# Expert output rows scaled by their gate, with the first-norm row added, before they are stored; the sum at the end on one engine

**Profiler page.** How to read it: one execution, slowest core, us unless ns; L and a number is a source line. 1 busy time by engine, 2 the same in 40 slices (tenths; PEclk the granted TensorE clock), 3 DMA queues, 4 the chain that set the end, 5 groups by cost and what they waited for, 6 DMA issues and landing times.

```text
span 844.8 us, 17815 instructions
## 1 busy us (share of the span) xinstructions
PE 704.0 (83%) x5146; PEld 336.8 (40%) x5147; DVE 546.5 (65%) x1195; ACT 530.1 (63%) x701; POOL 488.0 (58%) x382
## 2 busy tenths in 40 slices
PE   5687998999999999999999985824699998999600
PEld 2321222222222222222222213713598888888600
DVE  5686876788878878888788506879234333443276
ACT  5523887888889888898888776712333433343315
POOL 4473564465575655756657707016677777777662
PEclk9756999999999999999999997855799999999955
DMA  5444664332323323233232212400111211113254
GB/s 200 155 165 151 188 202 120 89 76 75 78 70 85 79 75 80 66 86 82 72 79 73 52 33 87 125 7 0 41 52 51 53 50 53 50 53 50 44 174 125
DMA packets 56181, 72.70 MB, mean 86 GB/s; under 512 B 14004, under 2 KB 37044, under 8 KB 55764
## 3 DMA queue, kind: packets, MB, share of 16 engines
q1 hardware_dynamic: 50228, 60.48, 25.2%
q0 software_dynamic: 5056, 10.36, 4.8%
q10 hardware_dynamic: 864, 1.45, 0.5%
HBM read 36.77 MB, written 18.45 MB: 65 GB/s over the span
## 4 chain that ended last, share of the span: by engine, by line
PE 68%; DVE 11%; DMA 7%; SPq 5%; ACT 4%; POOL 3%; issue 3%; ACTq 0%; DVEq 0%; POOLq 0%
PE bank L503 14%; PE bank L494 14%; PE bank L486 13%; PE bank L640 12%; PE bank L653 7%; DMA arena<-m_parts 2%; DVE wgate L1262 2%; PE bank L429 2%; DVE arena L1191 2%; SPq L267 1%; SPq L288 1%; DMA v_all<-first_norm,arena 1%; SPq L269 1%; ACT arena L787 1%; PE bank L625 1%
## 5 line engine op out<-in xcount | busy, mean ns | idle before, releaser
L1019 DVE TENSOR_REDUCE neg_max<-bank 128x1 f32<-128x512 f32 x512 | 330.0, 686 | 86.5 <-PE bank L421 85.4
L757 ACT ACTIVATE arena<-bank 128x1024 f32<-128x1024 f32 x256 | 260.7, 1023 | 68.3 <-PE bank L494 56.2
L421 PE MATMUL bank<-arena 48*128 48x512 bf16 x512 | 168.6, 401 | 3.8 <-DVE neg_max L1019 3.1
L868 POOL TENSOR_TENSOR l_buf<-e_buf,l_buf 128x1024 f32<-128x1024 f32 x32 | 75.3, 2354 | 154.3 <-ACT e_buf L715 154.3
L503 PE MATMUL bank<-arena 50*128 50x512 bf16 x512 | 155.4, 384 | 0.0
L494 PE MATMUL bank<-mask,fold 128*64 128x512 f16 x1024 | 137.9, 388 | 8.8 <-DMA arena<-m_parts 8.0
L486 PE MATMUL bank<-arena,v_cur 128*9 128x512 f32 x1024 | 133.9, 595 | 0.1
L1231 DVE SCALAR_TENSOR_TENSOR mask<-bank,mask 128x512 f32<-128x512 f32 x78 | 53.9, 691 | 113.6 <-ACT mask L820 113.6
L640 PE MATMUL bank<-e_buf,arena 128*128 128x256 f16 x936 | 117.0, 276 | 9.8 <-DVE mask L1231 6.1
L640 PEld LDWEIGHTS bank<-e_buf,arena 128*128 x936 | 91.2, 99 | 24.1 <-issue 13.2
L820 ACT ACTIVATE mask<-bank 128x512 f32<-128x512 f32 x78 | 46.6, 597 | 86.0 <-PE bank L640 86.0
(11 more groups left out here) (178 smaller groups left out, 717.5 us busy)
## 6 DMA issues: line engine op xcount, KB each, us to landing
mask<-arena SPq DMA_DIRECT2D x128, 128.0 KB, 2.3
arena<-qk_parts SPq DMA_DIRECT2D x60, 96.0 KB
wup<-expert_rows SPq DMA_DIRECT2D x16, 256.0 KB, 3.2
arena<-qk_parts SPq DMA_DIRECT2D x60, 64.0 KB
qk_parts<-arena SPq DMA_DIRECT2D x4, 768.0 KB, 4.3
qk_parts<-wup SPq DMA_DIRECT2D x4, 768.0 KB, 6.4
head_outputs<-o_sb SPq DMA_DIRECT2D x128, 18.0 KB
arena<-qk_parts SPq DMA_DIRECT2D x68, 32.0 KB
```

Source lines behind the costliest of these rows:

```text
L421: mm(sm[c % 2], qs[r][0:MROW, b * L + c * P:b * L + (c + 1) * P], ks[r][0:MROW, b * L:(b + 1) * L], start=True, stop=True).then_inc(S["sm_ ...
L757: A(probs[kc][:, half * 1024:(half + 1) * 1024], st[half][:], ACT.Exp, scale=TPMS).then_inc(S["exp_done"], 1)
L868: nc.gpsimd.tensor_tensor(l_buf[:], e_buf[par][:], l_buf[:], ALU.subtract).then_inc(S["mask_sub"], 1)
L1019: V.tensor_reduce(neg_max[:, r, c16:c16 + 1], sm[c16 % 2], AX.X, ALU.max, negate=True).then_inc(S["sm_done"], 1)
```

**Old kernel.**

| | before |
|---|---|
| time, median of 3 runs (lowest to highest) | 843.65 us (842.54 to 843.92) |
| the profiled execution: its own time, its span | 846.59 us, 844.8 us |
| busy PE, DVE, ACT, POOL (share of the span) | 83%, 65%, 63%, 58% |
| first gather issued, first expert transpose | 591.88 us, 598.52 us |
| last output product ends, last scatter issued | 797.7 us, 800.6 us |
| in the window 640 to 660 us: busy PE, DVE, ACT, POOL | 19.16, 7.98, 7.80, 15.28 us |
| in the window 815 to 820 us: busy PE, DVE, ACT, POOL | 0, 4.86, 1.35, 3.01 us |

**Reference program.**

```python
x = _layernorm(x + attention(x))            # first norm, eps 1e-5
logits = xf @ wg.T + bg                      # xf: 4096 x 128
vals, idx = jax.lax.top_k(logits, 2)
weights = softmax(masked)                    # zero but for the two chosen experts
for e in range(8):
    g = xf @ Wgate[e].T                      # 512 hidden
    u = xf @ Wup[e].T
    h = g * jax.nn.sigmoid(g) * u
    out = out + h @ Wdown[e].T * weights[:, e:e + 1]
x = _layernorm(x + out)                      # second norm
```

**Modification.**

- In the expert loop DVE, not ACT, takes the output rows out of PSUM: times the row's gate, plus the row's first-norm values (of the gathered tile), in one operation for each 128 rows. The gates are doubled, and so the sum of a token's two rows is twice the value that is normed; the epsilon of the second norm is four times as large.
- The gates of both choices are stored behind each first-norm row in DRAM (rows of 130 values instead of 128, stored as 4,096 pieces of 8 bytes), so that a gather of 130 values brings them; three small DVE operations per tile pick the right one. The rings of gathered and of output tiles have eight places instead of four, and one pass of the loop is eight tiles.
- In the tail SP issues the loads of the first choices and ACT those of the second, all at once; DVE adds a whole group of 512 columns in one operation; POOL has no work, and the sum and the norm are done in place.

```diff
 RING = 4
-XR = 4
+XR = 8
 TW = 2 * P
...
 AHEAD = 4
+XW = H + 2
 EW = (NE - 1) * HID + P
...
         o_dram = dram("head_outputs", (NH, HD + 1, T))
-        x1_dram = dram("first_norm", (T, H))
+        x1_dram = dram("first_norm", (T, XW))
         y_dram = dram("expert_rows", (2 * T + EB * P, H))
...
         RC += 2 * EB
-        place, tile_of, gatew = (arena[:, RC + 2 * NT * k:RC + 2 * NT * (k + 1)] for k in range(3))
+        place, tile_of, gates = (arena[:, RC + 2 * NT * k:RC + 2 * NT * (k + 1)] for k in range(3))
+        gatew = gates.rearrange("p (t s) -> p t s", s=2)
         pos_i, pos_m, pos_d = (arena[:, RC + 2 * NT * k:RC + 2 * NT * (k + 1)].bitcast(I32) for k in range(3, 6))
         RC += 12 * NT
-        gidx, sidx = ([arena[:, RC + 8 * k + 2 * i:RC + 8 * k + 2 * i + 2].bitcast(I32) for i in range(XR)]
+        gidx, sidx = ([arena[:, RC + 2 * XR * k + 2 * i:RC + 2 * XR * k + 2 * i + 2].bitcast(I32) for i in range(XR)]
                       for k in range(2))
...
         cmp = spare[:, 11 * 256:11 * 256 + ET * NE].rearrange("p (t e) -> p t e", e=NE)
-        xs = [[spare[:, 3400 + H * (2 * i + n):3400 + H * (2 * i + n + 1)] for n in range(2)] for i in range(XR)]
+        xs = [arena[:, 4096 + 2 * XW * i:4096 + 2 * XW * (i + 1)].rearrange("p (n c) -> p n c", n=2) for i in range(XR)]
         v_cur = [sb(f"v_cur{i}", [P, NT, HD + 1]) for i in range(2)]
...
         den, rden = e_buf[0][:, 0, :], e_buf[0][:, 1, :]
-        l_flat = l_buf[:].rearrange("p i t -> p (i t)")
-        yo = [l_flat[:, TW * i:TW * (i + 1)] for i in range(XR)]
+        yo = [w[:].rearrange("p i t -> p (i t)")[:, TW * i:TW * (i + 1)] for w in (l_buf, e_buf[0]) for i in range(4)]
...
-        z_all = tok_tiles(wgate[:])
-        yg = [[tok_tiles(wup[:, YT * H * (2 * i + s):YT * H * (2 * i + s + 1)]) for s in range(2)] for i in range(4)]
+        yg = [[tok_tiles(w[:, YT * H * i:YT * H * (i + 1)]) for w in (wup, wdown)] for i in range(NT // YT)]
         wqkvo = sb("wqkvo", [P, 4, H])
...
         edp = sb("edp", [P, NT])
+        bias3 = sb("bias3", [P, 1])
+        which = sb("which", [P, EB, 2])
+        whichr = sb("whichr", [P, XR, 2, 2])
+        picked = sb("picked", [P, XR, 2, 2])
+        rowgate = sb("rowgate", [P, XR, 2])
...
             sp.dma_start(rconst, a["c_route"]).then_inc(S["route_loaded"], 16)
             for b in range(0, B, 2):
                 sp.wait_ge(S["x1_ready"], 4 * b + 8)
-                sp.dma_start(x1_dram[b * L:(b + 2) * L, :].rearrange("(t p) c -> p t c", p=P),
+                sp.dma_start(x1_dram[b * L:(b + 2) * L, 0:H].rearrange("(t p) c -> p t c", p=P),
                              x1[:, 4 * b:4 * b + 8, :]).then_inc(S["x1_stored"], 16)
+            sp.wait_ge(S["gates_ready"], 1)
+            sp.dma_start(x1_dram[:, H:].rearrange("(t p) c -> p t c", p=P), gatew).then_inc(S["gates_stored"], 16)
             for r in range(XR):
                 sp.wait_ge(s2["y_scattered"][r], 32 * ((ET - 1 - r) // XR + 1))
             for k in range(NT // YT):
-                wait(sp, S["z_ready"], k - 3)
-                for s in range(2):
-                    at = s * T + k * YT * P
-                    sp.dma_start(yg[k % 4][s], y_dram[at:at + YT * P, :].rearrange("(t p) c -> p t c", p=P)
-                                 ).then_inc(s2["yg_loaded"][k % 4], 16)
+                sp.dma_start(yg[k][0], y_dram[k * YT * P:(k + 1) * YT * P, :].rearrange("(t p) c -> p t c", p=P)
+                             ).then_inc(s2["yg_loaded"][k], 16)
             for k in range(NT // YT):
                 sp.wait_ge(S["out_ready"], YT * (k + 1))
                 sp.dma_start(out[k * YT * P:(k + 1) * YT * P, :].rearrange("(t p) c -> p t c", p=P),
-                             z_all[:, YT * k:YT * (k + 1), :]).then_inc(S["stored"], 16)
+                             yg[k][0]).then_inc(S["stored"], 16)
             sp.wait_ge(S["stored"], 16 * (NT // YT))
...
                 for n in range(2):
-                    last = nc.tensor.transpose(xtp[:, n * P:(n + 1) * P], xs[r][n], ident)
+                    last = nc.tensor.transpose(xtp[:, n * P:(n + 1) * P], xs[r][:, n, 0:H], ident)
                 last.then_inc(S["xT_ready"], 1)
...
-            yp = banks[3]
-
             def x_high(r, i):
...
                 nc.scalar.mul(xT[r % 2][0], banks[2][:, 0:TW], SX).then_inc(S["xhi_ready"], 1)
-
-            def y_copy(r, i):
-
-                act.wait_ge(S["down_done"], 2 * i + 2)
-                nc.scalar.copy(yo[r].rearrange("p (n c) -> p n c", n=2),
-                               yp[:].rearrange("p (n c) -> p n c", n=2)[:, :, 0:H]).then_inc(S["yo_ready"], 1)
...
                     silu(0, i)
-                    if not (peeled and i < 1):
-                        y_copy((r - 1) % XR, i - 1)
                     silu(1, i)
...
             loop(act, 0, (ET + XR - 1) // XR, expert, True)
-            y_copy((ET - 1) % XR, ET - 1)
-
+            for r in range(XR):
+                act.wait_ge(s2["y_scattered"][r], 32 * ((ET - 1 - r) // XR + 1))
+            for k in range(NT // YT):
+                at = T + k * YT * P
+                act.dma_start(yg[k][1], y_dram[at:at + YT * P, :].rearrange("(t p) c -> p t c", p=P)
+                              ).then_inc(s2["yg_loaded"][k], 16)
             for k in range(NT // YT):
...
                 act.wait_ge(S["z_stats"], k + 1)
-                A(sd[:, tiles], mv[:, tiles, 1], ACT.Sqrt, bias=bias2[:]).then_inc(S["sd2_ready"], 1)
+                A(sd[:, tiles], mv[:, tiles, 1], ACT.Sqrt, bias=bias3[:]).then_inc(S["sd2_ready"], 1)
                 act.wait_ge(S["norm_ready"], 4 + k + 1)
                 for t in range(YT * k, YT * (k + 1)):
-                    A(z_all[:, t, :], z_all[:, t, :], ACT.Identity, bias=shift[:, t:t + 1], scale=rstd[:, t:t + 1]
+                    A(yg[k][0][:, t % YT, :], yg[k][0][:, t % YT, :], ACT.Identity, bias=shift[:, t:t + 1], scale=rstd[:, t:t + 1]
                       ).then_inc(S["out_ready"], 1)
...
                 wait_alone(pool, S["pool_turn"], S["meta_ready"], i + 1)
-                wait_alone(pool, S["pool_turn"], S["xT_ready"], i - XR + 1)
+                wait_alone(pool, S["pool_turn"], S["yo_ready"], i - XR + 1)
                 for n in range(2):
                     nc.gpsimd.indirect_dma_start(
-                        xs[r][n], None, x1_dram,
+                        xs[r][:, n], None, x1_dram,
                         bass.IndirectOffsetOnAxis(ap=gidx[r][:, n:n + 1].bitcast(U32), axis=0)
...
             pool.wait_ge(S["x1_stored"], 16 * B // 2)
+            pool.wait_ge(S["gates_stored"], 16)
             for i in range(AHEAD):
...
-            for k in range(NT // YT):
-                pool.wait_ge(s2["yg_loaded"][k % 4], 32 * (k // 4 + 1))
-                nc.gpsimd.tensor_tensor(
-                    yg[k % 4][1], yg[k % 4][1],
-                    gatew[:, NT + YT * k:NT + YT * (k + 1)].unsqueeze(2).broadcast_to([P, YT, H]), ALU.mult
-                ).then_inc(S["y1_ready"], 1)
-                pool.wait_ge(S["y1_ready"], 2 * k + 1)
-                nc.gpsimd.tensor_tensor(yg[k % 4][1], yg[k % 4][1], x1[:, YT * k:YT * (k + 1), :], ALU.add
-                                        ).then_inc(S["y1_ready"], 1)
-
...
             V.memset(bias2[:], EPS)
+            V.memset(bias3[:], 4.0 * EPS)
             V.memset(ones[:], 1.0)
...
             dve.wait_ge(S["edelta_ready"], 1)
-            link(V.tensor_scalar(edp[:], edl[:], 1.0, None, ALU.add))
-            link(V.reciprocal(gatew[:, 0:NT], edp[:]))
-            V.tensor_tensor(gatew[:, NT:2 * NT], gatew[:, 0:NT], edl[:], ALU.mult)
+            link(V.tensor_scalar(edp[:], edl[:], 0.5, 0.5, ALU.mult, ALU.add))
+            link(V.reciprocal(gatew[:, :, 0], edp[:]))
+            V.tensor_tensor(gatew[:, :, 1], gatew[:, :, 0], edl[:], ALU.mult).then_inc(S["gates_ready"], 1)
...
             link(V.scalar_tensor_tensor(result, sm[1][:, 0:EB], float(P), result, ALU.mult, ALU.add))
-            link(V.tensor_scalar(source, result, float(T + P) - 0.5, float(-T), ALU.is_ge, ALU.mult))
-            link(V.tensor_tensor(source, source, result, ALU.add))
+            link(V.tensor_scalar(which[:, :, 1], result, float(T + P) - 0.5, 1.0, ALU.is_ge, ALU.mult))
+            V.tensor_scalar(which[:, :, 0], which[:, :, 1], -1.0, 1.0, ALU.mult, ALU.add)
+            link(V.scalar_tensor_tensor(source, which[:, :, 1], float(-T), result, ALU.mult, ALU.add))
             link(V.tensor_scalar(source, source, float(-P), 0.0, ALU.add, ALU.max))
...
                                        ).then_inc(S["xlo_ready"], 1)
+
+            def row_gate(r, i):
+
+                dve.wait_ge(S["xT_ready"], i + 1)
+                V.tensor_copy(whichr[:, r].rearrange("p n s -> p (n s)"),
+                              which[:].rearrange("p e s -> p (e s)")[:, bass.ds(4 * i, 4)]).then_inc(S["which_ready"], 1)
+                dve.wait_ge(S["which_ready"], i + 1)
```

(34 more changed lines are left out.)

**Predicted.** The prediction took POOL's indirect transfers (202 us) as nearly the whole expert loop, and DVE as pacing the tail once POOL left it. Tail 17 us less and loop 1 us less: 843.65 - 17 - 1 = 825.5 us, range 818 to 834 us.

**Outcome.**

| | before | after |
|---|---|---|
| time, median of 4 runs (lowest to highest) | 843.78 us (842.54 to 845.15) | 833.84 us (832.79 to 835.46) |
| the profiled execution: its own time, its span | 846.59, 844.8 us | 832.79, 831.0 us |
| second tile's transposes to the end of the last output product | 598.52 to 797.71: 199.2 us | 595.51 to 796.22: 200.7 us |
| from there to the end of the span (the tail) | 47.1 us | 34.8 us |

The account below looks back on a forecast made before the run.

Parts of the forecast that it names:

- the four terms of the forecast: First tail rows landed near 805 us; eight DVE groups 17.6 us; ending near 827.5 us; loop 1 us less.
- the tail's mechanism: Tail: POOL's two passes feed DVE and its four sums take 3.80 us beside POOL, 1.15 us alone; removing POOL shortens it.
- the gain in the tail: Tail behind the expert loop: without POOL it ends near 827.5 us instead of 844.8, 17 us less.
- From the end of the last product to DVE's first sum: Tail's start: loads need 3.25 us to land, the first pair landed near 805 us.
- For eight groups: Tail on DVE: sum 0.65 us, statistics 0.88, moments, reciprocal and shift 0.65; 2.2 us a group, 17.6 us for eight.
- Behind DVE's last moments: Tail's end: DVE done near 823 us, then last scaling (1.65 us), its square root and store, ending near 827.5 us.
- whether ACT keeps up per group: Tail: ACT needs about 2 us a group against DVE's 2.2 us, so DVE sets the pace.
- the loop, forecast 1 us less: Expert loop of 39 tiles: eight tiles per pass may save part of PE's 11.4 us of issue gaps; 1 us less.
- POOL's transfers bind the loop before: Expert loop: POOL's 158 indirect transfers, 0.98 us plus about 0.3 us issue, are 202 us, nearly the whole loop; this stays.
- DVE's longer turn holds PE by 0.5 us in every tile: Expert loop, slower case: 39 times 0.5 us is 20 us, time 846 us; chance of slower 0.03.
- the store of the gates is hidden: Ahead of the expert loop: the store of 4,096 pieces of 8 bytes is hidden behind the table building.

**Why the prediction was right in direction and gave nearly twice the gain.**

The kernel became 9.9 us faster (843.78 to 833.84 us), because POOL left the tail: the tail fell from 47.1 to 34.8 us, and the loop ahead of it grew by 1.5 us. Forecast were 18 us less and 825.5 us. The range of 818 to 834 us holds the measured median by 0.2 us, with two of the four runs above its end; that it holds it is luck, since each of the four terms of the forecast (three of the tail and the loop) was too low.

**Right: the tail's mechanism.** In the tail before, POOL scaled each second choice and added the first-norm row in two passes, and DVE summed beside it. DVE's stretch from the first sum to the last moments fell from 29.7 us (808.26 to 837.97 us) to 19.0 us (805.07 to 824.05 us), 10.7 us less:

- 9.3 us is what DVE had lost to POOL (10.7 less 2.8 plus 1.4, the next two points). The trace of before shows 9.0 us of it as slow operations, and no wait: behind its first sum DVE waited for none of POOL's results. Its four sums took 3.80, 3.68, 2.98 and 2.15 us in four groups and 1.15 us in the other four, 8.0 us lost, and two operations of four columns took 0.53 and 0.77 us instead of 0.16 us, 1.0 us lost.
- 2.8 us is less work: a group undisturbed by POOL took 2.63 us with four sums and takes 2.28 us with one, eight times.
- 1.4 us came back as a new wait for ACT.

Ahead of this stretch, the first sum stood 2.56 us behind the landing of its rows before, for two passes of POOL, and starts at once now; of that 1.7 us is left, since the rows land 0.8 us later behind the last product (8.8 us against 8.0 us).

Two runs bear on the cause. The kernel before with all loads of the tail called at once, and POOL kept, was no faster (846.24 us against 843.34 us), so waiting for places was not it. The changed kernel with POOL's two passes put back as idle work, with nobody waiting for them, took 3.1 us more (836.91 us): running beside DVE is enough to cost time. That it cost 9.3 us in the kernel before is read from the durations in its trace and not from a run.

The Trainium skill, in "SBUF — State Buffer", section "SBUF: two separate sides", says that POOL and a DVE operation with two SBUF inputs share a port pair as a lock, held for the whole instruction. The trace agrees: four sums of 1.15 us took up to 4.79 us beside POOL, a sum ended 0.54 us behind the POOL pass that was running when it began, and the statistics, with one input, stayed at 0.87 us.

**Too large: the gain in the tail, forecast 17 us, measured 12.3 us.** Three terms of the sum were sized too small.

- From the end of the last product to DVE's first sum it had 7.3 us (to 805 us); it took 8.85 us. In the trace of before the rows had landed 8.0 us behind the product already. With sixteen loads called at once the first pair took 4.2 us from its issue instead of 3.25 us.
- For eight groups it had 17.6 us; it took 19.0 us. The work was 17.6 us as forecast, but ACT issued its eight loads first, the later four at 1.3 to 1.5 us each, and only then the table load of 1.28 us, and DVE waited 1.40 us for the first square root. The forecast asked only whether ACT keeps up per group.
- Behind DVE's last moments it had 4.5 us, for one scaling, its square root and the store; it took 6.95 us. The norm of each group stands behind the next group's sums, so two groups' scalings of 1.65 us, a square root and the last store are still to come. That order was visible in the trace of before, where 6.8 us follow the last moments.

The Trainium skill gives the table load as about 1,283 ns ("ScalarE: Activation LUTs", "What ACT_TABLE_LOAD costs"); the trace has 1.28 us.

**Off: the loop, forecast 1 us less, measured 1.5 us more (199.2 to 200.7 us; a second trace of the same loop, from the run with idle passes, has 200.2 us).** That POOL's transfers bind the loop before held: with eight tiles in a pass instead of four, and nothing else changed, the loop was 199.3 us and the time 842.58 us, although PE's gap at each return is about a microsecond. What the prediction had only as a warning, that DVE's longer turn holds PE by 0.5 us in every tile and costs 20 us, happened in part: DVE takes the output rows behind the hidden values, and PE waits about 0.3 us per tile for it. Returns included, PE's own pace went from 4.88 to about 5.16 us per tile, and POOL's four transfers of a tile take 5.16 us. So two limits now stand at the same height. With ACT taking the output rows again the loop was 199.8 us (831.34 us), with one gather per tile instead of two 200.3 us (832.94 us), with both 187.2 us (816.50 us). PE's delay was hidden behind POOL's transfers, and cost 1.0 to 1.5 us instead of 20 us.

**Right: the store of the gates is hidden.** It was issued at 560.7 us and landed 7.8 us later; the first gather started at 588.9 us.

**What to carry to other kernels.**

Work on POOL can slow DVE without DVE ever waiting for its result, where DVE has operations with two inputs in SBUF beside it: look for the same DVE operation at two durations. When a stage has a floor (here four indirect transfers of 1.29 us per tile), add up each engine's time per tile, waits and the loop's return included, before crediting a saving on another: a gain under the floor is worth nothing, and a loss is hidden. Count the end of a pipeline apart: what follows the last item of the slowest engine, and what an engine must do before its first item, such as issuing loads or changing a table.

**What the runs showed of the hardware.**

- DMA issues on ACT: with 16 loads of 256 KB called at once from SP and ACT, the first four on ACT took 0.44 to 0.53 us each and the later four 1.32 to 1.50 us, and ACT did nothing else meanwhile. From 803 to 809 us the DMA engines moved 334 GB/s on average. What holds the later issues no run tested.
- Size of the operation doesn't protect it: beside POOL, a DVE operation of 128x4 with two SBUF inputs took 0.62 to 0.72 us instead of 0.16 us, and a single sum of 128x128 up to 1.42 us instead of 0.34 us.
- The price of sharing goes both ways: beside DVE's operations with two inputs, POOL's pass of 1.26 us took up to 1.67 us.
- PE's gap at a return of the loop was about 1 us whether a pass had four tiles or eight (5.64 and 5.67 us from tile to tile where others stand 4.63 us apart).
